# Position rows added on VectorE, one K=16 gate product per block, row norms on GpSimd

### Which function is being tuned?

```python
tok = einsum('bnd,de->bne', patchify(x, 16), W) + b              # 768 -> 256
h   = concat([cls, tok], 1) + pos_embedding
h   = (h - mean(h)) * rsqrt(var(h) + 1e-5) * gamma + beta
h   = concat([h, txt], 1)
# attention
n = layernorm(h)
q, k, v = heads(n @ Wq), heads(n @ Wk), heads(n @ Wv)
h = h + (softmax(q @ k.T / 8 + relative_bias) @ v) @ Wo
# experts
n = layernorm(h)
w, e = softmax(top2(n @ gate_w))
s = silu(n @ Wu[e]) * (n @ Wv[e])
h = h + sum_over_two(w * (s @ Wo[e]))
```

### What was edited?

Three parts.

1. Patch tokens: the last product of each of the 9 tiles (a one-hot matrix with 36 position rows and the bias row) goes; a table `posx` of repeated position rows is loaded for each tile, GpSimd adds the bias to it, and VectorE adds it as it takes the tile from PSUM (ScalarE copied it before).
2. Gate mixing: the gate weights are split into high and low parts before their transpose and lie side by side (16 columns), so that one product with a selection matrix of 16 rows mixes a block, where two products of 8 rows did. The four products and what follows them are spread over slots 6 and 7.
3. Both row norms, on ScalarE and VectorE before, run on GpSimd.

```diff
-        6: (qk + [("wT", k, 0)], v + [("mix", k, i) for i in range(FT)]),
+        6: (qk[:1] + [("wT", k, 0)] + qk[1:] + [("mix", k, 0)],
+            [("mix", k, 1)] + v[:1] + [("mix", k, 2)] + v[1:] + [("mix", k, 3)]),
...
+            def load_pos(t):
+                if t >= 2:
+                    job = Job("tok", 0 if t == 2 else t - 1, 0)
+                    sp.wait_ge(taken[job.bank], job.before + 1)
+                r = P * t % NPATCH
+                sp.dma_start(pos_of[t], posx[r:r + P, :]).then_inc(pos_loaded[int(t == 1)], 16)
...
# TensorE
                     for kt in range(KT):
-                        pe.matmul(ps[:, 0:D], xt[side][:, kt, :], Wtok[:, kt, :], start=(kt == 0), stop=False)
-                    mm = pe.matmul(ps[:, 0:D], where[:].rearrange("p a b -> p (a b)")[:, r:r + P], posb[:, :],
-                                   start=False, stop=True)
+                        mm = pe.matmul(ps[:, 0:D], xt[int(g == 1)][:, kt, :], Wtok[:, kt, :], start=(kt == 0),
+                                       stop=(kt == KT - 1))
...
-                        mm = pe.transpose(ps[0:E, RT * t:RT * t + RT], gate[:, t, :], ident[0:RT, 0:RT])
+                        mm = pe.transpose(ps[0:2 * E, RT * t:RT * t + RT], gate_parts[:, t, :], ident[0:RT, 0:RT])
...
-                    pe.matmul(ps[:, 0:COLS], select[:, i, :], wT[0][:, :], start=True, stop=False)
-                    mm = pe.matmul(ps[:, 0:COLS], select[:, i, :], wT[1][:, :], start=False, stop=True)
+                    mm = pe.matmul(ps[:, 0:COLS], select[:, i, :], wT[:, :], start=True, stop=True)
...
# ScalarE
-                if kind == "tok":
...
-                    act.copy(tokx[g % 2][:], ps[:, 0:D]).then_inc(taken[job.bank], 1)
...
-            def normalise_back(g):
...
-            def normalise_front(g, tiles):
...
+            def high_part(g, t):
+                job = Job("mix", g, t)
+                act.wait_ge(taken[job.bank], job.before + 1)
+                act.copy(sT[0][:, t, :], act_f[:, t, :]).then_inc(s_hi, 1)
...
                     if back and n == 7:
-                        for t in range(FT):
-                            job = Job("mix", b - 1, t)
-                            act.wait_ge(taken[job.bank], job.before + 1)
-                            act.copy(sT[0][:, t, :], act_f[:, t, :]).then_inc(s_hi, 1)
+                        high_part(b - 1, 2)
+                        high_part(b - 1, 3)
...
+                    if back and n == 5:
+                        act.wait_ge(gate_whole, b)
+                        act.copy(gate_hi_part[:], gate_parts[:, :, 0:E]).then_inc(gate_rounded, 1)
+                    if back and n == 6:
+                        high_part(b - 1, 0)
+                        high_part(b - 1, 1)
...
# VectorE
+                if kind == "tok":
+                    dve.wait_ge(pos_ready, g + 1)
+                    if g >= 2:
+                        dve.wait_ge(tok_stored[g % 2], 16 * RUNS_UPTO[g - 2])
+                        dve.wait_ge(ln_out["front"], g - 1)
+                    dve.tensor_tensor(tokx[g % 2][:], ps[:, 0:D], pos_of[g], ALU.add).then_inc(free, 1)
...
-            def shift_of(kind, g):
...
-            def normalise_text():
...
+            def top2_low_part(g):
+                dve.wait_ge(gate_rounded, g + 1)
+                lo_part(gate_parts[:, :, E:2 * E], gate_parts[:, :, 0:E], gate_hi_part[:]).then_inc(gate_ready, 1)
...
# GpSimd
+            def normalise_back(g):
+                w = ln["back"]
+                pool.wait_ge(ln_rstd["back"], g + 1)
+                for t in range(TILES):
+                    last = pool.tensor_scalar(xn[:, t, :], h_res[g % 2][:, t, :], w["mv"][0:RT, t, 0:1],
+                                              w["rs"][0:RT, t:t + 1], ALU.subtract, ALU.mult)
+                last.then_inc(ln_out["back"], 1)
+
+            def normalise_front(g, tiles):
+                w = ln["front"]
+                pool.wait_ge(ln_rstd["front"], g + 1)
+                for t in tiles:
+                    pool.tensor_scalar(xn_tok[t % 2][:], tokx[t % 2][:], w["mv"][:, t % 2, 0:1], w["rs"][:, t % 2:t % 2 + 1],
+                                       ALU.subtract, ALU.mult)
+                pool.tensor_scalar(xn_text[:], text[:], w["mv"][:, 2, 0:1], w["rs"][:, 2:3],
+                                   ALU.subtract, ALU.mult).then_inc(ln_out["front"], 1)
+
+            def add_bias(t):
+                pool.wait_ge(pos_loaded[int(t == 1)], 16 * (1 if t < 2 else t))
+                pool.tensor_tensor(pos_of[t], pos_of[t], btok_rows[:], ALU.add).then_inc(pos_ready, 1)
...
                     if back and n == 1:
                         power("back", b - 1)
+                        normalise_back(b - 1)
+                    if front and n == 3:
+                        power("front", b + 1)
+                        normalise_front(b + 1, tiles)
...
+                    if back and n == 6:
+                        low_part(b - 1, 0)
+                        low_part(b - 1, 1)
+                    if n == 6 and b + 3 < XTILES:
+                        add_bias(b + 3)
```

More of the change, by code:

```diff
@@ L76 @@
 ORDER = [j for b in BODIES for n in range(SLOTS) for part in slot_jobs(b, n) for j in part]
-SIDED = ("xf", "xb", "logit", "wT")
+SIDED = ("xf", "xb", "logit")
 NUMBER = {j: i for i, j in enumerate(ORDER)}
@@ L114, with build @@
 RUNS_UPTO = [sum(len(RUNS[i]) for i in range(t % 2, t + 1, 2)) for t in range(XTILES)]
-def build(nc, xp, txt, wtok, btok, cls, pos, gamma, beta, wqkv, wo, table, gatew, wup, wdown, onehot, h0, skewed, out):
+def build(nc, xp, txt, wtok, btok, cls, pos, posx, gamma, beta, wqkv, wo, table, gatew, wup, wdown, onehot, h0, skewed, out):
     with ExitStack() as ctx:
@@ L139, in build @@
         ident = sb("ident", [P, P])
-        select = sb("select", [E, FT, P], F32R)
+        select = sb("select", [2 * E, FT, P], F32R)
         earlier = sb("earlier", [P, E, E])
@@ L149, in build @@
         xt = [sb(f"xt{i}", [P, KT, P]) for i in range(2)]
-        posb = sb("posb", [PK, D])
-        where = sb("where", [PK, REP, NPATCH])
+        btok_rows = sb("btok_rows", [P, D])
+        pos_rows = sb("pos_rows", [P, D])
         RT8 = sb("RT8", [HEADS, NREL])
@@ L160, in build @@
         ln = {k: dict(st=sb(f"st_{k}", [P, n, 6]), mv=sb(f"mv_{k}", [P, n, 2]), ve=sb(f"ve_{k}", [P, n]),
-                      rs=sb(f"rs_{k}", [P, n]), nm=sb(f"nm_{k}", [P, n]))
+                      rs=sb(f"rs_{k}", [P, n]))
               for k, n in (("cls", 1), ("clsn", 1), ("tok", 2), ("front", 3), ("back", TILES))}
@@ L183, in build @@
         wrec = sb("wrec", [RT, TILES])
-        wT = pair_of("wT", [E, COLS])
+        gate_parts = sb("gate_parts", [RT, TILES, 2 * E])
+        gate_hi_part = sb("gate_hi_part", [RT, TILES, E], F32R)
+        wT = sb("wT", [2 * E, COLS], F32R)
         act_f = sb("act_f", [P, FT, COLS])
@@ L190, in build @@
         y = act_f[:].rearrange("p t c -> p (t c)")[0:RT, 0:TILES * D].rearrange("p (t e) -> p t e", t=TILES)
-        select_f = h_res[0][0:E].rearrange("e t d -> e (t d)")[:, 0:FT * P].rearrange("e (t m) -> e t m", t=FT)
+        select_f = h_res[0][0:2 * E].rearrange("e t d -> e (t d)")[:, 0:FT * P].rearrange("e (t m) -> e t m", t=FT)
         cls32, pos32 = aT[0:BATCH, 0, 0:D], aT[0:BATCH, 1, 0:D]
         clsn32 = xn[0:BATCH, 0, :]
+        pos_of = [pos_rows[:], Q[1][:, 0:D]] + [pos_rows[:]] * (XTILES - 2)
         onehot_sb = wo_part[0:BUCKETS, 0, 0:NREL]
@@ L198, in build @@
         psS, psT, psC, psD = pb("psS", 2), pb("psT", 2), pb("psC", 1), pb("psD", BANKS)
-        tok_consts, affine_consts, cls_consts, table_consts, gate_const, wtok_loaded = map(
-            sem, ("tok_consts", "affine_consts", "cls_consts", "table_consts", "gate_const", "wtok_loaded"))
+        btok_loaded, affine_consts, cls_consts, table_consts, gate_const, wtok_loaded = map(
+            sem, ("btok_loaded", "affine_consts", "cls_consts", "table_consts", "gate_const", "wtok_loaded"))
         ones_ready, affine_done, affine_ready = map(sem, ("ones_ready", "affine_done", "affine_ready"))
-        rel_done, rel_ready, skew_stored, bias_loaded, where_ready = map(
-            sem, ("rel_done", "rel_ready", "skew_stored", "bias_loaded", "where_ready"))
+        rel_done, rel_ready, skew_stored, bias_loaded, pos_ready = map(
+            sem, ("rel_done", "rel_ready", "skew_stored", "bias_loaded", "pos_ready"))
+        pos_loaded = [sem(f"pos_loaded{i}") for i in range(2)]
         clsn_aggr, clsn_var, clsn_rstd, clsn_ready, clsT_done, clsT_hi, clsT_ready = map(
@@ L228, in build @@
         res_loaded = [sem(f"res_loaded{i}") for i in range(2)]
-        ln_aggr, ln_var, ln_rstd, ln_shift, ln_out = ({k: sem(f"{nm}_{k}") for k in ("tok", "front", "back")} for nm in (
-            "ln_aggr", "ln_var", "ln_rstd", "ln_shift", "ln_out"))
+        ln_aggr, ln_var, ln_rstd, ln_out = ({k: sem(f"{nm}_{k}") for k in ("tok", "front", "back")} for nm in (
```

(91 more changed lines are left out.)

12 lines of the change are left out of this document (4 added, 8 removed).

### What does the profiler show before the change?

One profiled execution on the slowest core, in us unless ns is written; L12 is line 12 of the kernel. 1 busy time (PEld: TensorE's weight loads), 2 busy tenths in 40 slices (PEclk: granted clock), 3 DMA queues, 4 the chain that ended last, 5 costly groups with the idle time before them and its releaser, 6 DMA issues.

```text
span 583.4 us, 13884 instructions
## 1 busy us (share of the span) xinstructions
PE 541.2 (93%) x5540; PEld 499.8 (86%) x5540; DVE 329.3 (56%) x798; ACT 292.3 (50%) x689; POOL 215.8 (37%) x233
## 2 busy tenths in 40 slices
PE   6778899999999999999999999999999999899575
PEld 4567788889998999899999999899999999898574
DVE  2555866684556653675456653675547645655331
ACT  1346565566535653565436653555446653564121
POOL 2133433344524543343423542344434442434022
PEclk8989999999999999999899989999999989898877
DMA  7452212000011001100011001100010001000000
GB/s 222 78 171 76 82 46 83 29 11 11 1 50 38 11 1 29 49 11 10 1 51 37 11 1 34 44 11 11 8 43 10 2 2 40 1 1 2 21 0 21
DMA packets 13817, 19.86 MB, mean 34 GB/s; under 512 B 2274, under 2 KB 10137, under 8 KB 13721
## 3 DMA queue, kind: packets, MB, share of 16 engines
q1 hardware_dynamic: 13219, 18.44, 10.9%
q10 hardware_dynamic: 534, 0.53, 0.3%
HBM read 14.89 MB, written 5.13 MB: 34 GB/s over the span
## 4 chain that ended last, share of the span: by engine, by line
PE 77%; ACT 8%; DVE 7%; issue 4%; POOL 2%; DMA 1%; ACTq 0%; DVEq 0%
PE psD L371 15%; PE psD L372 12%; PE psD L373 12%; PE psC L505 6%; PE psS L483 6%; PE psD L391 5%; PE psT L493 4%; PE psD L416 3%; PE psD L469 2%; PE psD L470 2%; PE psD L471 2%; ACT prob L615 2%; POOL prob L991 1%; ACT V L576 1%; DVE mx L887 1%
## 5 line engine op out<-in xcount | busy, mean ns | idle before, releaser
L371 PE MATMUL psD<-XT_hi,Wqkv_hi 128*128 128x276 f32 x384 | 126.9, 330 | 2.0 <-DVE XT_lo L684 2.0
L1008 POOL TENSOR_TENSOR prob<-prob,rc 69x552 f32<-69x552 f32 x64 | 72.3, 1130 | 152.3 <-DVE rc L919 152.3
L991 POOL TENSOR_TENSOR prob<-prob,mx 69x552 f32<-69x552 f32 x64 | 70.8, 1107 | 141.5 <-DVE mx L887 141.5
L372 PE MATMUL psD<-XT_lo,Wqkv_hi 128*128 128x276 f32 x384 | 114.8, 299 | 0.0
L373 PE MATMUL psD<-XT_hi,Wqkv_lo 128*128 128x276 f32 x384 | 114.2, 297 | 0.0
L371 PEld LDWEIGHTS psD<-XT_hi,Wqkv_hi 128*128 128x128 f32 x384 | 75.6, 197 | 8.4 <-issue 1.6
L882 DVE TENSOR_TENSOR prob<-psS,bias 69x552 f32<-69x552 f32 x64 | 46.4, 726 | 53.3 <-PE psS L483 53.3
L373 PEld LDWEIGHTS psD<-XT_hi,Wqkv_lo 128*128 128x128 f32 x384 | 76.1, 198 | 0.0
L372 PEld LDWEIGHTS psD<-XT_lo,Wqkv_hi 128*128 128x128 f32 x384 | 76.1, 198 | 0.0
L917 DVE TENSOR_REDUCE sm<-prob 69x8 f32<-69x552 f32 x64 | 46.0, 719 | 47.2 <-ACT prob L615 47.2
L643 ACT CAST ctxT_hi<-psC 128x276 fp32r<-128x276 f32 x64 | 24.9, 389 | 68.4 <-PE psC L505 68.4
(11 more groups left out here) (162 smaller groups left out, 1207.3 us busy)
## 6 DMA issues: line engine op xcount, KB each, us to landing
xt<-xp SPq DMA_DIRECT2D x9, 384.0 KB, 3.1
stage<-wqkv SPq DMA_DIRECT2D x6, 384.0 KB, 4.4
out<-act_f SPq DMA_DIRECT2D x8, 276.0 KB
h_res<-h SPq DMA_DIRECT2D x4, 276.0 KB
xt<-h SPq DMA_DIRECT2D x4, 276.0 KB
text<-txt SPq DMA_DIRECT2D x8, 128.0 KB, 2.5
h<-txt SPq DMA_DIRECT2D x8, 128.0 KB
act_f<-wqkv SPq DMA_DIRECT2D x2, 384.0 KB, 6.5
```

Of the source, the lines that this page charges most:

```text
L371: pe.matmul(out_ap, w[0], x[0], start=first, stop=False)
L372: pe.matmul(out_ap, w[0], x[1], start=False, stop=False)
L991: pool.tensor_tensor(pr[:], pr[:], mx[m % 2][:].unsqueeze(2).to_broadcast((S, 2 * GB, S)), ALU.subtract).then_inc(shifted, 1)
L1008: pool.tensor_tensor(pr[:], pr[:], rc[m % 2][:].unsqueeze(2).to_broadcast((S, 2 * GB, S)), ALU.mult).then_inc(probs_ready, 1)
```

### What were the times without the change?

| what | value |
|---|---|
| median of three runs | 586.56 us |
| the profiled execution's own time | 585.26 us |
| its span in the trace | 583.4 us |
| mean granted TensorE clock | 0.952 of full speed |
| TensorE matmul busy | 541.2 us (93%) |
| VectorE busy | 329.3 us (56%) |
| ScalarE busy | 292.3 us (50%) |
| GpSimd busy | 215.8 us (37%) |
| chain that ended last | PE 77%, ACT 8%, DVE 7%, issue 4%, POOL 2%, DMA 1% |

### Faster or slower?

| what | before | after |
|---|---|---|
| median, us | 585.79 (4 runs, 584.38 to 589.16) | 635.22 (4 runs, 634.66 to 635.58) |
| span of the profiled execution, us | 583.4 | 633.6 |
| mean granted TensorE clock | 0.952 | 0.908 |
| TensorE matmul busy, us | 541.2 | 563.7 |
| VectorE, ScalarE busy, us | 329.3, 292.3 | 317.5, 280.3 |

The account below looks back on a forecast made before the run. The prediction took TensorE to bound the kernel. Its terms, 5.7 + 8 + 2 + 3 - 3.5, came to 15 us off 586.6, giving 571.5 us, with 560 to 583 as the range.

Parts of the forecast that it names:

- The bound: Whole kernel: TensorE, on the chain that ended last for 77% of the span; other engines' gains count only where it waited.
- The one-hot product, 5.7 us: Patch tokens: the product holds TensorE 0.63 us a tile; removing it from nine tiles saves 5.7 us.
- The mixing, 8 us and 2 us of clock: Gate mixing: four spread products replace eight, 1.3 us less a group, 8 counted; the clock behind recovers 2 us in all.
- The norm on GpSimd, 3 us gained: Slot 2: norm leaves ScalarE's chain, three GpSimd tiles take about 2.3 us, softmax hardly held; 0.5 us a group, 3 us.
- The side named as strongest: GpSimd norm at 1.5 us a tile: copies over 2 us late twice a group, clock falls; some 590 us, no separate chance.
- Start and tail, 2 and 1.5 us: Costs: serial GpSimd tiles and position-row loading at the start, 2 us; second norm and gate rounding in the tail, 1.5 us.

### Why was the prediction wrong?

The forecast was 571.5 us, faster, by taking work off TensorE. The measured outcome, 635.2 us and 49 slower, has two causes of like size, each mainly a wait of under 2 us on TensorE in every body, with a fall of its clock behind it. Both norms on GpSimd cost 26 us: the kernel before took 613.1 us with this part alone (the front norm's statistics moved forward with it), and 586.5 without it. The spreading of the mixing over slot 6 cost 29 us on top of that: with the old order of that slot the changed kernel took 606.3 in place of 635.2, and with one VectorE operation taken before the softmax sum, 604.6. With neither of the two, the rest of the change was faster than the kernel before, 580.1 us against 584.8.

- **The bound.** That TensorE's queue bounds the kernel was right and was misread. It says what a removed product is worth; it does not say that the engine stays fed. In the bodies both losses are TensorE waiting for a PSUM bank that another engine's in-order queue held; at the start and in the tail it waits for the norm itself, 6.9 and 7.4 us against 2.9 and 5.0 before.
- **The one-hot product, 5.7 us.** Right by itself. Slot 1 became 0.77 us shorter, and with position rows and the single gate product alone the kernel took 580.1 against 584.8 us. Beside the full second norm on GpSimd it was given back at once: the norm ends no sooner, and slot 2 took 7.55 us with the one-hot product gone against 6.58 with it, so this term and the norm's do not simply add. (Those two kernels, both with the old order of slot 6, took 606.3 and 613.1 us; the difference lies in the start, 2.6 us, and in slots 6 and 7, 5.5 us, where the clock fell in fewer bodies.)
- **The mixing, 8 us and 2 us of clock.** This step failed. The prediction took the 1.9 us of eight products for time of which four products, spread, would free 1.3. But that stretch goes at the pace at which banks come free: in the old order the four single products still take 1.78 us and free 0.13 us in slot 6 (6.72 against 6.85). The prediction does not follow the spread order through VectorE's queue: there mixing product 1 lies behind the softmax sum, which waits for the exponential, so it is taken 2.19 us after it began, and TensorE stands for 1.36 us. With that operation moved forward the stand is gone and slots 6 and 7 shrink from 20.1 to 15.8 us, 1.4 of it wait, the rest mostly clock. Its guess that the clock would come back was not wrong in kind: with that operation moved, slot 7 ran at 1.00 in all of bodies 1 to 6, where before it was 0.84 in four of them; in the changed kernel as it stood it was 0.73 to 0.78.
- **The norm on GpSimd, 3 us gained.** This step failed by its price and by what follows. A tile was priced at 0.75 us from a 128x276 operation with two inputs, 2.3 us for three, to end just as the softmax subtract starts. The norm's own form takes 1.28 us, 3.85 for three. The subtract thus started 4.8 us after the start of the power (the norm's 1/sqrt) in place of 3.1, 1.7 us late and not on time, and exponential, V copy and TensorE followed. With the second norm cut to 8 of 256 columns (1.18 us) the changed kernel took 609.3 us, 25.9 less. The gain looked for, 0.5 us a group, then appears in part: slot 2 is 0.3 us shorter than before.
- **The side named as strongest.** The prediction's own rival, some 590 us, was a norm tile of 1.5 us on GpSimd, with late copies and a clock that falls as well. It was the right mechanism for the norms' half, and mis-sized: the norms alone gave 613.1. Nothing in the prediction named the other half, the bank held in slot 6. The clock was counted as a small addition; in slot 3 it costs about as much as the wait: with the cut norm slot 2 is 1.8 us shorter and slot 3 is 1.5 shorter.
- **Start and tail, 2 and 1.5 us.** The start was right, 2.4 us. What follows body 6 took 6.2 us more, of which slots 2 and 3 of body 7 are 3.4; in the last second norm TensorE waits 7.4 us for GpSimd, against 5.0 for ScalarE before.

The Trainium skill, "GPSIMD Engine Reference", section 4.1, says that elementwise work with two inputs is about twice as slow on GpSimd as on VectorE, and that with one input it is "roughly line-rate". This trace does not agree for this operation: three tiles of 92x256 with two per-row scalars took GpSimd 3.64 us in the tail, 1.21 each, where VectorE in the kernel before took 0.40 for one of them. The measurement decides. The Trainium skill, "TensorE: Matmul & The Clock Gate", section "A second HAM failure mode: psum-queue depth-cycling", tells of short idles between groups of matmuls that cycle through PSUM banks and bring the clock down, so that throughput is lost between bursts. Slot 6 of the changed kernel agrees: a bank wait of 1.36 us, then a granted clock of 0.74 over slot 7, and 1.00 once the wait is gone. It is not the whole of it: in the kernel before the clock fell to 0.84 there after a slot 6 with 0.15 us of idle time.

What stays open: slot 3 is still 9.97 us with the cut norm, 1.0 over before. TensorE waits there 0.9 us for VectorE to take an up product of the experts, which stands behind the front statistics that the change moved forward; every kernel with the norms on GpSimd shows this wait and none of the three without them does, but the move was not undone by itself. Nor was the first norm's share of the 26 us measured apart from the second's, and no kernel had both norms back and mixing product 1 taken early.

### What carries over to other kernels?

Before work is moved or spread, write down for each PSUM bank which engine takes its result and what stands ahead of that in this engine's queue; a take behind an operation that waits for a third engine holds the bank for that engine's delay. Price an operation on the engine it moves to by a row of the same form there, not by one of like size. Work taken off TensorE is worth nothing where TensorE then waits for a chain that did not move. In this kernel a wait of one or two us cost about two to three times itself, the fall of the clock included (1.36 us became 4.3 in slots 6 and 7).

### What did the runs show of the hardware?

- GpSimd's one-input operation with two per-row scalars costs more than its two-input one: 1.28 us for 92x256 in slot 2, against 0.77 for 128x276. Cut to 8 columns it costs 0.39 (1.18 for three).
- The fall of the clock is not a fixed function of the wait. The unchanged slot 7 took 8.92 or 10.45 us in different bodies of one execution, and slot 3 took 9.99 and 10.11 in bodies 1 and 2 and 11.5 in bodies 3 to 6 with the norms alone on GpSimd.
- Some VectorE operations are held while GpSimd works, and some are not. In the kernel before, a 92x256 norm tile that VectorE began beside GpSimd's softmax subtract took 0.99 us and ended 0.15 us after the subtract, in slot 2 of all seven bodies that have it; in the tail, with GpSimd idle, it took 0.40. The same goes for a 92x192 product of the gating, 0.95 to 0.99 us beside GpSimd's softmax scaling and ending 0.21 us after it, 0.35 us alone. Beside GpSimd's power of 128x3 the same product took 0.35 us (with the second norm cut), and VectorE's sum of scores from PSUM with the bias took its usual 0.72 us beside GpSimd work as well. Why one pair collides and another does not, no run here tells.
